# Order of ScalarE, VectorE's statistics and GpSimd at the seam of two stages: tanh before norm in the next-to-last double-step unit, means earlier, gating of x later

## The diff under test

In unit 10, ScalarE negates the means of pair 2 ahead of the norm `xn` of pair 1, and runs the tanh of step 21 ahead of the norm `zn` of pair 2. GpSimd adds the gate row to x of pair 2 (`xg_of(2)`) in unit 10 behind `nmA`, no longer at the end of unit 9. The other units and the other engines keep their order; no work is added or removed.

```diff
# GpSimd, unit2
-                if u == ML + 1:
-                    xg_of(1)
+                if u in (ML + 1, ML + 2):
+                    xg_of(m)
                 if norm:
                     pool.wait_ge(s_zn, 2 * m + 2)
...
-                if has(m, 1, NU - 2):
+                if has(m, 2, NU - 3):
                     xg_of(m + 1)
# ScalarE, unit2
                 if u == ML + 1:
...
                     ngA_of(1)
+                if u == ML + 2:
+                    ngA_of(2)
                 if has(m - 1, 1, NU - 1):
                     xn_of(m - 1)
...
                 if u == ML + 1:
                     step(2 * u + 1)
                     hi_of(0)
+                if u == ML + 2:
+                    step(2 * u + 1)
                 if has(m, 0, NU):
-                    if m != 1:
+                    if m not in (1, 2):
                         ngA_of(m)
                     act.wait_ge(s_nA, m + 1)
                     act.wait_ge(s_x1, m)
                     normal(zn, m, nmA, rstdA, s_zn)
-                if rec and u != ML + 1:
+                if rec and u not in (ML + 1, ML + 2):
                     step(2 * u + 1)
```

## The computation

```python
def attn(x, A, B, C, gamma, beta):           # x: (8, 1024, 256)
    xb = einsum('bsd,ed->sbe', x, B)
    def step(h, xb_t):
        h = tanh(h @ A.T + xb_t)
        return h, h @ C.T
    _, ys = scan(step, zeros, xb)
    return layernorm(transpose(ys) + x) * gamma + beta

def ffn(x, ...):                             # T = 64 tokens a row, batch 64
    def step(c, xt):
        ft = sigmoid(xt @ wf.T + c @ uf.T + bf)
        it = sigmoid(xt @ wi.T + c @ ui.T + bi)
        gt = tanh(xt @ wc.T + c @ uc.T + bc)
        return ft * c + it * gt, None
    c_final, _ = scan(step, c0, x)
    return tanh(einsum('tbi,oi->tbo', x, wo) + c_final @ uo.T + bo)

h = layernorm(x) * (1 + ca) + sa
x = x + ga * attn(h, ...)
h = layernorm(x) * (1 + cb) + sb
x = x + gb * ffn(h, ...)
```

## The kernel as it stood

| what | value |
| --- | --- |
| median of 3 runs | 562.48 us |
| the profiled execution: time | 561.85 us |
| the profiled execution: span | 560.1 us |
| TensorE (PE) busy | 542.8 us, 97% |
| TensorE weight load busy | 532.4 us, 95% |
| VectorE (DVE) busy | 391.2 us, 70% |
| ScalarE (ACT) busy | 342.1 us, 61% |
| GpSimd (POOL) busy | 343.1 us, 61% |
| mean granted TensorE clock | 0.997 of full |
| chain that ended last: PE share | 84% |

### One profiled run, no edit

How to read it: one execution, slowest core, us unless ns; L and a number is a source line. 1 busy time by engine, 2 the same in 40 slices (tenths; PEclk the granted TensorE clock), 3 DMA queues, 4 the chain that set the end, 5 groups by cost and what they waited for, 6 DMA issues and landing times.

```text
span 560.1 us, 13427 instructions
## 1 busy us (share of the span) xinstructions
PE 542.8 (97%) x4620; PEld 532.4 (95%) x4620; DVE 391.2 (70%) x908; ACT 342.1 (61%) x862; POOL 343.1 (61%) x475
## 2 busy tenths in 40 slices
PE   6999999999989999999999999999999999999994
PEld 4899999999989999999999999999999999999983
DVE  6999888885757665555866676776677667666763
ACT  3777777775456555465765556666656556667551
POOL 4767777670466444454776666677666766678353
PEclk9999999999999999999999999999999999999998
DMA  8666445434243222222133333443333343233234
GB/s 271 183 199 200 134 147 152 136 101 153 89 131 104 70 72 73 79 69 77 57 106 102 105 104 92 115 132 99 95 95 95 96 126 107 89 101 90 63 117 152
DMA packets 58514, 64.10 MB, mean 114 GB/s; under 512 B 5408, under 2 KB 49736, under 8 KB 58448
## 3 DMA queue, kind: packets, MB, share of 16 engines
q1 hardware_dynamic: 58448, 63.26, 37.1%
HBM read 46.44 MB, written 16.81 MB: 113 GB/s over the span
## 4 chain that ended last, share of the span: by engine, by line
PE 84%; issue 4%; POOL 4%; DMA 2%; ACT 2%; DVE 1%; SPq 1%; POOLq 0%; DVEq 0%; ACTq 0%
PE psI L1569 13%; PE psOF L1569 13%; PE psG L1569 13%; PE psWR L1627 7%; PE psWR L1528 6%; PE psWR L1440 4%; PE psWR L1475 4%; PE psOF L1475 4%; PE psOF L1440 4%; PE psOF L1555 3%; PE psC L1555 3%; PE psT L1606 2%; PE psC L1492 1%; PE psT L1492 1%; DMA tA<-rows_d 1%
## 5 line engine op out<-in xcount | busy, mean ns | idle before, releaser
L649 POOL TENSOR_TENSOR hin<-hin,uvec 128x256 f32<-128x256 f32 x64 | 51.3, 822 | 30.3 <-ACT hin L811 30.3
L656 POOL TENSOR_TENSOR hsl<-hs,hsh 128x512 fp32r<-128x512 f32 x24 | 30.9, 1289 | 49.5 <-DVE state L1280 32.7
L1264 DVE SCALAR_TENSOR_TENSOR lo<-psT,cb1T,hi 128x256 fp32r<-128x256 f32 x60 | 26.3, 479 | 49.9 <-ACT hi L876 49.9
L690 POOL TENSOR_TENSOR zn<-zn,tA 128x512 f32<-128x512 f32 x32 | 45.6, 1426 | 12.0 <-ACT zn L849 12.0
L849 ACT ACTIVATE zn<-state,nmA,rstdA 128x256 f32<-128x256 f32 x64 | 35.0, 594 | 27.4 <-POOL nmA L680 27.4
L1528 PE MATMUL psWR<-hs,AT 128*128 128x128 f32 x368 | 49.6, 275 | 1.4 <-ACT hs L838 1.4
L1144 DVE TENSOR_TENSOR pre<-psWR,state 128x256 f32<-128x256 f32 x44 | 18.5, 420 | 46.1 <-PE psWR L1528 45.9
L663 POOL TENSOR_TENSOR xin<-xin,tA 128x512 f32<-128x512 f32 x32 | 41.3, 1290 | 13.5 <-DMA tA<-rows_d 13.5
L838 ACT ACTIVATE hs<-pre 128x256 f32<-128x256 f32 x44 | 18.3, 417 | 50.6 <-DVE pre L1144 50.5
L1098 DVE SCALAR_TENSOR_TENSOR hin<-xin,mvA,uvec 128x256 f32<-128x256 f32 x56 | 42.2, 792 | 8.9 <-DMA h_park<-hin 8.5
L1528 PEld LDWEIGHTS psWR<-hs,AT 128*128 128x128 f32 x368 | 45.2, 191 | 1.7 <-ACT hs L838 1.7
(11 more groups left out here) (384 smaller groups left out, 2307.1 us busy)
## 6 DMA issues: line engine op xcount, KB each, us to landing
h_park<-hin SPq DMA_DIRECT2D x32, 256.0 KB, 2.2
hin<-h_park SPq DMA_DIRECT2D x64, 128.0 KB
xin<-in_L_attn_x_dram SPq DMA_DIRECT2D x64, 128.0 KB
tA<-rows_d SPq DMA_DIRECT2D x32, 256.0 KB, 4.5
out_dram<-state SPq DMA_DIRECT2D x64, 128.0 KB
xin<-in_L_attn_x_dram SPq DMA_DIRECT2D x28, 256.0 KB, 2.9
tW<-rows_d SPq DMA_DIRECT2D x32, 128.0 KB, 3.2
tG<-rows_d SPq DMA_DIRECT2D x24, 128.0 KB, 3.8
```

Source lines behind the costliest of these rows:

```text
L649: pool.tensor_tensor(h, h, sa, ALU.add).then_inc(a_h, 1)
L690: pool.tensor_tensor(two(zn[:, :]), two(zn[:, :]), both(tA[:, m % 2, 0:D]), ALU.mult).then_inc(s_zg, 1)
```

## Expected

The prediction took TensorE to bound the kernel: 1.43 us taken back before step 22, less 0.2 us before the transposes of pair 2, gives 1.2 us; 562.5 less 1.2 gives 561.3 us, range 560.4 to 562.6 us.

## Measured

New time over old: 0.9974, so close to no change.

The kernel after took 561.01 us, the median of 14 runs (560.44 to 562.03), against 562.5 us for the kernel before (561.62 to 564.12, 14 runs). The ratio is 0.9974, with a 95% interval of 0.9967 to 0.9981: about 1.5 us faster, and the interval reaches from 1.1 to 1.9 us. The span of the profiled execution went from 560.1 to 559.0 us.

The account below looks back on a forecast made before the run.

Parts of the forecast that it names:

- the place of the wait that remains: TensorE before the transposes of pair 2: the wait for the norm xn grows from 0.41 to about 0.6 us.
- a TensorE that works without a gap to the end: After the transposes of pair 2: TensorE runs densely, so the 1.2 us gain carries unchanged to the end.
- the copy hi of pair 1 on ScalarE starting sooner: ScalarE, unit 10: with nmA 1.2 to 1.3 us sooner, hi starts near 162.35 instead of 163.59 us, 1.2 us sooner.
- The tanh that comes too late: ScalarE, step 21: input ready at about 160.98 us, run at 163.28 us; ahead of zn it can run from 161.05 us.
- The part that is given back: TensorE: the whole 1.43 us before step 22 is taken back, but 0.2 us is lost again before pair 2's transposes.
- the chain of pair 2: Hi, lo, kept part, residual, GpSimd's low part and second norm move up by only about 1.2 us.
- its gain at the seam: At the transposes of pair 2, 170.3 us: 1.43 less 0.2, so 1.2 us gained.

## Afterwards

### Why the prediction was right

I forecast 561.3 us, 1.2 us faster. The kernel took 561.01 us, 1.5 us faster (ratio 0.9974, interval 0.9967 to 0.9981), and 561.37 us, 1.2 us faster, when it was timed again. The mechanism held: a queue order made the tanh and hi late, and only part of TensorE's gap could be kept. Two steps missed, though neither moved the sum by much: the place of the wait that remains, and a TensorE that works without a gap to the end.

**The main cause.** The gain comes from the copy hi of pair 1 on ScalarE starting sooner. Counted from the residual of pair 1, hi started at 7.14 us before and at 5.82 us after, 1.32 us sooner (the forecast had 1.2 us). The transposes of pair 2 on TensorE followed hi by 6.75 to 6.77 us in every trace taken, so they came 1.30 us sooner. That chain goes through VectorE's low part and kept part, the residual, GpSimd's low part and the second norm; VectorE's statistics of the residual run beside GpSimd's low part and end within 0.05 us of it. What had held hi back was mostly GpSimd: its 1.28 us addition to x stood ahead of the small product nmA, for which the norm zn waited 1.25 us, and hi stands behind zn on ScalarE. Of the 1.32 us, 0.99 us is zn starting sooner, and 0.33 us is the tanh no longer standing between zn and hi. In the kernel after zn waits for nothing but its turn: ScalarE's own queue now sets the pace there. The transposes of pair 1, which hi reads, end by the profile only 0.10 us ahead of hi (162.60 and 162.70 us), so hi could hardly come sooner still.

**How the parts share the gain.** With GpSimd's addition moved alone the kernel took 561.5 us against 562.6 us (ratio 0.9976), and the trace had 0.88 us of the 1.30 us. With ScalarE's two moves alone it took 562.39 us (ratio 0.9994, interval 0.9985 to 1.0002), and the trace had 0.30 us. The two add up to 1.18 us; the other 0.12 us needs both, because once the addition is out of the way nmA waits 0.45 us for the means. Early means remove that wait, of which 0.11 us reaches zn. With all but the early means the trace had 0.74 us: the tanh, put ahead of means that stay where they were, pushes them back, and GpSimd waits 0.88 us for them. That is less than GpSimd's move alone gives. The times of these two kernels (both 561.5 us) can't tell this apart; the traces do. GpSimd's move with the early means alone, the tanh left behind zn, was not run. By an estimate from the starts in these traces (nmA 4.36 us behind the residual of pair 1, zn 0.22 us behind nmA and hi another 1.30 us behind zn) hi would start at about 5.88 us instead of 5.82 us, so the tanh's move may add only some 0.06 us to the other two. The Trainium skill, "Perfetto Trace Analysis", section "Optimization Strategies", says to work on the engines that block the critical path when the matmul engine stands idle; the traces agree once the wait is followed past ScalarE, which TensorE waited for and whose moves alone gave 0.30 us, to GpSimd, whose move alone gave 0.88 us.

**The tanh that comes too late.** The step of the forecast was that the tanh of step 21 had its input at about 160.98 us and ran only at 163.28 us because of its place in the queue, and that, put ahead of zn, it would run right behind xn. This held: it ran 1.12 us behind the start of xn, as against 3.44 us before, and TensorE's gap of 1.43 us before step 22 went altogether. The Trainium skill, "PSUM — Partial Sum Buffer", section "Engine vs sequencer instructions", says that "ScalarE/VectorE/GpSimdE queues are strict FIFO"; the trace agrees, with a ready tanh that waited 2.3 us behind a norm whose operand was missing.

**The part that is given back.** The forecast said that of the 1.43 us only 1.2 us is kept, because the chain of pair 2 moves by only 1.2 us. This was right in mechanism and nearly in size: the chain moved by 1.30 us. The forecast put the whole remainder into the wait for xn before the transposes of pair 2, growing from 0.41 to about 0.6 us. That step missed: this wait stayed at 0.43 us (0.41 us before), and the remainder opened one place earlier, as a new wait of 0.26 us before the gate matmuls of pair 1: they write the accumulator that VectorE's kept part (forget gate times old state of pair 0) has to read first. The forecast had the kept part on the chain of pair 2 but put no wait of TensorE for it. The sum does not depend on it, since both waits lie on the same chain. TensorE's waits here fell from 1.84 us in all (1.43 and 0.41 us) to 0.69 us (0.26 and 0.43 us), by 1.15 us; almost all of the other 0.15 us of the 1.30 us is that TensorE's matmuls ahead of step 21 took 0.14 us longer in the one profile of the kernel before. Without a wait, step 22 also followed the transposes 0.43 us after their start, where it had been 2.02 us: 1.59 us sooner for a gap of 1.43 us, as the new matmuls overlap the end of those ahead of them.

**Carried to the end.** The forecast carried the gain unchanged to the end through a dense TensorE. TensorE was not dense: near the end it waited four times in the kernel before as in the kernel after, 3.06 us in all (0.78, 1.01, 0.27 and 1.00 us) and 2.90 us (0.78, 1.04, 0.27 and 0.81 us). The second of these waits, before:

```profile
512.12 0.36 PE L1569 MATMUL psOF<-hi,wfT_hi 128*128 128x256 f32 x1 [1.01 <-DVE gf L1192]
```

After:

```profile
511.38 0.36 PE L1573 MATMUL psOF<-hi,wfT_hi 128*128 128x256 f32 x1 [1.04 <-DVE gf L1196]
```

The gain came through them almost whole all the same. The first wait ended 299.92 us behind the transposes of pair 2 before and 299.90 us after, the second 341.78 and 341.91 us, and the last tanh came 381.73 and 381.90 us behind them: 0.17 us more, most of it from between the first two waits. For the second wait a second trace of the kernel after and the trace of ScalarE's moves alone also have 341.92 and 341.93 us, those of the other two kernels 341.78 us; the cause stays open. From the residual of pair 1 to the last tanh the kernel after was then 1.13 us shorter (395.62 and 394.49 us), and 1.16 us in its second trace. So it is in part luck that the forecast's 1.2 us fits so well: its gain at the seam was 0.1 us too small, and the 0.17 us lost behind it stood in no term. The larger gain of the first comparison, 1.5 us, lies with 1.13 us inside its interval (1.1 to 1.9 us), and the second comparison gave 1.2 us. No cause of a gain beyond the seam is needed.

### What to carry to other kernels

When an engine stands idle for a result, follow the engine that gives the result to its own wait before moving anything: here TensorE waited for ScalarE, but ScalarE waited for GpSimd. Mending the visible link alone turned a gap of 1.43 us into one of 1.30 us behind the next 20 matmuls, and kept 0.3 us. Put a short operation that others wait for (0.20 us) ahead of a long one that nobody wants yet (1.28 us), and then see which operand of the short one arrives last. What a move is worth can depend on the others: the tanh's move gave the 0.30 us of ScalarE's part alone, but by the estimate above only some 0.06 us beside the other two. So run a change without each of its moves in turn. To tell a removed wait from a moved one, measure from a row that no version changes to one where the streams meet again.

### What was not expected of the hardware

TensorE's gate matmuls between the first and step 21 of unit 10 took longer in the one profile of the kernel before than in the others: 36 matmuls from 155.16 to 159.40 us, 4.24 us, against 155.59 to 159.69 us, 4.10 us, in the kernel after, at a granted clock of 1.00 in this stretch of both. From the residual of pair 1 to step 21 it was 2.95 us in that profile, and 2.80 to 2.81 us in the five others, among them the kernel with ScalarE's moves alone, in which all engines do the same up to there as before. It cost nothing, as the chain that set the end ran through GpSimd there, and its cause stays open. Otherwise the engines were steadier than the whole: the stretches on this chain repeat within 0.02 us between traces, while single runs of the kernel before lie up to 2.6 us apart, so changes of this size are read far better from the trace than from the time.
